# A second split chunk held in PSUM, singly signalled first replicas and a tower waited for by quarters, in a CIN and tower kernel

**Profile.** One profiled execution on the slowest core, in us unless ns is written; L12 is line 12 of the kernel. 1 busy time (PEld: TensorE's weight loads), 2 busy tenths in 40 slices (PEclk: granted clock), 3 DMA queues, 4 the chain that ended last, 5 costly groups with the idle time before them and its releaser, 6 DMA issues.

```text
span 1739.2 us, 27574 instructions
## 1 busy us (share of the span) xinstructions
PE 1673.5 (96%) x6870; PEld 1288.8 (74%) x6870; DVE 1549.0 (89%) x5160; ACT 1295.6 (74%) x4378; POOL 1490.4 (86%) x1106
## 2 busy tenths in 40 slices
PE   0599999999999999999999999999999999999999
PEld 0377777777777777777777777777777777777784
DVE  0599999999999999999999999999999999999982
ACT  1477777877877777787777777778777777877872
POOL 7897899999999999999999999999999977777771
PEclk9999999999999999999999999999999999999999
DMA  4521221221222122122122212212212221221100
GB/s 114 170 70 53 82 81 44 81 79 58 70 82 72 50 85 82 43 82 82 59 66 82 76 49 82 82 44 78 85 61 63 82 76 44 80 79 45 33 1 1
DMA packets 84371, 119.48 MB, mean 69 GB/s; under 512 B 13201, under 2 KB 34321, under 8 KB 84082
## 3 DMA queue, kind: packets, MB, share of 16 engines
q1 hardware_dynamic: 75586, 112.73, 20.3%
q0 software_dynamic: 8192, 4.21, 1.6%
q10 hardware_dynamic: 432, 0.79, 0.1%
HBM read 109.29 MB, written 8.39 MB: 68 GB/s over the span
## 4 chain that ended last, share of the span: by engine, by line
PE 96%; POOL 2%; DMA 1%; issue 1%; ACT 1%; DVE 0%; ACTq 0%; SPq 0%; DVEq 0%
PE ps L569 27%; PE ps L568 27%; PE ps L567 27%; PE ps L557 10%; POOL emb L239 2%; PE ps L561 1%; PE ps L551 1%; PE ps L550 1%; PE ps L553 1%; PE ps L640 1%; PE ps L600 0%; PE ps L599 0%; DMA x_rep<-x_by_field 0%; ACT scaled L335 0%; PE ps L648 0%
## 5 line engine op out<-in xcount | busy, mean ns | idle before, releaser
L335 ACT ACTIVATE scaled<-ps,emb 128x128 f32<-128x128 f32 x4096 | 1172.3, 374 | 352.6 <-PE ps L569 345.4
L485 DVE SCALAR_TENSOR_TENSOR acc<-ps,emb,acc 128x128 f32<-128x128 f32 x3328 | 959.5, 341 | 51.4 <-PE ps L569 43.9
L567 PE MATMUL ps<-w_lo,p_hi 128*128 128x512 f32 x2048 | 878.0, 429 | 3.3 <-DVE p_lo L457 1.5
L569 PE MATMUL ps<-w_hi,p_lo 128*128 128x512 f32 x2048 | 803.8, 392 | 0.0
L568 PE MATMUL ps<-w_hi,p_hi 128*128 128x512 f32 x2048 | 801.4, 391 | 0.0
L246 POOL TENSOR_TENSOR scaled<-scaled 128x1024 f32<-128x1024 f32 x256 | 615.6, 2405 | 120.5 <-ACT scaled L335 118.1
L567 PEld LDWEIGHTS ps<-w_lo,p_hi 128*128 128x128 f32 x2048 | 385.0, 188 | 130.8 <-issue 47.1
L568 PEld LDWEIGHTS ps<-w_hi,p_hi 128*128 128x128 f32 x2048 | 384.8, 188 | 123.3 <-issue 45.2
L569 PEld LDWEIGHTS ps<-w_hi,p_lo 128*128 128x128 f32 x2048 | 384.3, 188 | 84.3
L249 POOL TENSOR_TENSOR scaled<-scaled 128x512 f32<-128x512 f32 x256 | 330.6, 1291 | 20.1
L239 POOL DMA_INDIRECT emb<-table,ids_sb x256 | 266.2, 1040 | 49.7 <-issue 20.5
(11 more groups left out here) (52 smaller groups left out, 471.4 us busy)
## 6 DMA issues: line engine op xcount, KB each, us to landing
x_rep<-x_by_field SPq DMA_DIRECT2D x381, 256.0 KB
x_by_field<-x_t SPq DMA_DIRECT2D x128, 64.0 KB
emb<-table,ids_sb POOLq DMA_INDIRECT x256, 2.4
scaled<-filt SPq DMA_DIRECT2D x1, 2048.0 KB, 12.4
t_w<-w_top SPq DMA_DIRECT2D x2, 512.0 KB
x_rep<-x_by_field ACTq DMA_DIRECT2D x3, 256.0 KB
w_in<-filt SPq DMA_DIRECT2D x1, 384.0 KB, 3.8
w_in<-filt_t SPq DMA_DIRECT2D x1, 384.0 KB, 3.9
```

The source lines that it names most:

```text
L335: one = nc.scalar.activation(scaled[:, g % 3, H_BANK * c + j, :], ps[:, A_AT + n % A_RING, j * N2:(j + 1) * N2], ACT.Copy, scale=field_sca ...
L485: nc.vector.scalar_tensor_tensor(to, ps[:, D_AT + n % D_RING, j * N2:(j + 1) * N2], field_scalar(g, H_BANK * (A_BANKS + c) + j), before, A ...
L567: nc.tensor.matmul(to, p_hi[:, t % 2, cols], w1_lo[:, c, :], start=True, stop=False)
L569: return nc.tensor.matmul(to, p_lo[:, t % 2, cols], w1_hi[:, c, :], start=False, stop=True)
```

**Timings so far.**

| what | value |
|---|---|
| time, median of 3 runs | 1741.2 us (1741.07 to 1741.52) |
| time of the profiled execution, and its span | 1741.01 us, 1739.2 us |
| TensorE busy | 1673.5 us (96%) |
| VectorE busy | 1549.0 us (89%) |
| ScalarE busy | 1295.6 us (74%) |
| GpSimd busy | 1490.4 us (86%) |
| TensorE's wait for the first z1 chunk | 58.5 us, once |
| TensorE's waits in the tower (L640, for ScalarE) | 1.5 us, in 2 places |
| TensorE's waits for ScalarE's ring and VectorE's ring (L567) | 1.3 us and 0.3 us |
| one z1 product (L446), one low part of the half chunk (L452), mean | 679 ns, 723 ns |
| one high part (L315), mean | 647 ns |

**Computes.**

```python
e = jnp.stack([tbl_0[ids[:, 0]], ..., tbl_31[ids[:, 31]]], axis=1)    # 1024 x 32 fields x 32 dims
...
x0 = prev = e
for W in (filter_0, filter_1):              # 1024 -> 128 and 4096 -> 128
    z = jnp.einsum('bhd,bmd->bhmd', x0, prev)
    b, h, m, d = z.shape
    cur = jax.nn.relu(jnp.einsum('bpd,pn->bnd', z.reshape(b, h * m, d), W[0]))
    prev = cur
    outs.append(cur)
z = jnp.sum(jnp.concatenate(outs, axis=1), axis=-1)                   # 1024 x 256
h = jnp.concatenate([z, dense_ctx], axis=1)                           # 1024 x 272
h = jnp.maximum(h @ W_top1 + b_top1, 0.0)                             # 512
h = jnp.maximum(h @ W_top2 + b_top2, 0.0)                             # 256
y = h @ W_top3
```

**Modification.** The parts are independent. (1) Chunk 1 of the first layer is split like chunk 0 from the third tile on. VectorE writes its product over x in the PSUM bank, as the last of the five; ScalarE copies the high part from there into `z1_hi`, and VectorE (not GpSimd, as for chunk 0) subtracts to make the low part. The steps at which the pieces of a tile run are laid out anew. (2) The six replicas of the first tile have a semaphore each, and the two queues take them alternately. The second tile's `l1` chunks run between the first products for ScalarE instead of after them. (3) In the tower, `t2` waits for each quarter of the hidden layer by itself, and `t3` for each half; the first half's `t3` comes ahead of the second half's `t2`.

```diff
-SPLIT = 1
-LOW_POOL = 1
+SPLIT = 2
+IN_PSUM = 1
...
-L1_AT = {10: 1, 12: 2, 14: 3}
-L1_END = {0: 0, 2: 4}
-L1_ORDER = (1, 2, 3, 0)
+L1_AT = {9: 2, 11: 3, 13: 0, 15: 4}
+L1_END = {1: 1}
+L1_ORDER = (2, 3, 0, 4, 1)
 P_AT, SUM1_AT = 4, 5
-Z1_AT = {0: 0, 2: 1, 7: 2, 9: 3, 12: 4}
-HI_AT = {5: 0}
+Z1_AT = {2: 0, 3: 2, 6: 3, 8: 4, 9: 1}
+Z1_ORDER = (0, 2, 3, 4, 1)
+LOW_AT = 14
+HI_AT = {5: 0, 12: 1}
 LOW_AFTER = {2: 0}
-HALF_AT, R_AT, RELU_AT = 14, 15, 3
+HALF_HIGH_AT, HALF_AT = 10, 12
+R_AT, RELU_AT = 0, 3
...
-                            ).then_inc(rep_in[t % 2], 16)
+                            ).then_inc(rep_in[t % 2] if t else rep_first[n], 16)
+
+        def wait_replica(engine, t, n):
+            if t == 0:
+                engine.wait_ge(rep_first[n], 16)
+            else:
+                engine.wait_ge(rep_in[t % 2], 16 * REPS * ((t + 1) // 2 if t % 2 else t // 2))
...
             def place_r(t):
-                act.wait_ge(rep_in[t % 2], 16 * REPS * (t // 2 + 1))
+                wait_replica(act, t, 0)
                 if t >= 1:
                     act.wait_ge(z1_ready, Z1_OPS * t)
+                if t > SPLIT_FROM:
+                    act.wait_ge(z1_lo_dve, t - SPLIT_FROM)
...
-                nc.scalar.activation(z1_hi[:, n, :], z1[:, n, :], ACT.Copy).then_inc(z1_hi_ready, 1)
+                to, product = z1_hi[:, n, :], z1[:, n, :]
+                if n == IN_PSUM:
+                    to, product = to.rearrange("p (d g r) -> p d g r", d=D_TILE, g=GROUPS), by_dim(x_ps)
+                nc.scalar.activation(to, product, ACT.Copy).then_inc(z1_hi_ready, 1)
...
             def z1_chunk(t, n):
                 dve.wait_ge(r_ready, t + 1)
-                dve.wait_ge(rep_in[t % 2], 16 * REPS * (t // 2 + 1))
...
+                wait_replica(dve, t, 1 + n)
+                to = z1[:, n, :].rearrange("p (d g r) -> p g d r", d=D_TILE, g=GROUPS)
+                if n == IN_PSUM and t >= SPLIT_FROM:
+                    to = by_group(x_ps)
+                    dve.wait_ge(z1_ready, Z1_OPS * t + Z1_OPS - 1)
...
+            def z1_low(t):
+                dve.wait_ge(z1_hi_ready, SPLIT * (t - SPLIT_FROM) + IN_PSUM + 1)
+                rows = "p (d g r) -> p d g r"
+                nc.vector.tensor_tensor(z1_lo[:, IN_PSUM, :].rearrange(rows, d=D_TILE, g=GROUPS), by_dim(x_ps),
+                                        z1_hi[:, IN_PSUM, :].bitcast(F32).rearrange(rows, d=D_TILE, g=GROUPS),
+                                        ALU.subtract).then_inc(z1_lo_dve, 1)
...
+                elif n < SPLIT and t >= SPLIT_FROM:
                     pe.wait_ge(z1_hi_ready, SPLIT * (t - SPLIT_FROM) + n + 1)
+                    nc.tensor.matmul(to, w0_lo[:, n, :], z1_hi[:, n, :], start=first, stop=False)
+                    nc.tensor.matmul(to, w0_hi[:, n, :], z1_hi[:, n, :], start=False, stop=False)
+                    pe.wait_ge(z1_lo_dve if n == IN_PSUM else z1_lo_pool, t - SPLIT_FROM + 1)
+                    last = nc.tensor.matmul(to, w0_hi[:, n, :], z1_lo[:, n, :], start=False, stop=done)
                 else:
+                    pe.wait_ge(z1_ready, Z1_OPS * t + Z1_ORDER.index(n) + 1)
+                    last = nc.tensor.matmul(to, w0_in[:, 0, n, :], z1[:, n, :], start=first, stop=done)
...
-            for g in range(A_LEAD):
-                for c in range(A_BANKS):
-                    for_act(g, c)
-            for n in L1_AT.values():
-                l1(1, n)
+            between = dict(zip((2, 4, 5, 6), L1_AT.values()))
+            for n in range(A_LEAD * A_BANKS):
+                for_act(n // A_BANKS, n % A_BANKS)
+                if n in between:
+                    l1(1, between[n])
...
             def t2(half):
-                pe.wait_ge(t_act, 4 if half == 0 else 10)
                 for o in range(2):
                     for k in range(4):
+                        if o == 0:
+                            pe.wait_ge(t_act, 6 * half + k + 1)
...
+            t3(0)
             t2(1)
-            t3(0)
             t3(1)
```

More of the change, by code:

```diff
@@ L126, in build_dlrm, with by_group, by_dim @@
         s2_ps = ps[:, L1_BANK, 0:P]
+        x_ps = ps[:, R_BANK, :]
+        def by_group(columns):
+            return columns.rearrange("p (g d r) -> p g d r", g=GROUPS, d=D_TILE)
+        def by_dim(columns):
+            return columns.rearrange("p (g d r) -> p d g r", g=GROUPS, d=D_TILE)
         def chains_end(g):
@@ L143, in build_dlrm @@
         rep_in = [sem("rep_in_even"), sem("rep_in_odd")]
+        rep_first = [sem(f"rep_first_{n}") for n in range(SHIFTS + 2)]
         z1_ready = sem("z1_ready")
@@ L147, in build_dlrm @@
         z1_lo_pool = sem("z1_lo_pool")
+        z1_lo_dve = sem("z1_lo_dve")
         half_hi = sem("half_hi")
@@ L155, in build_dlrm @@
         l1_chunks = sem("l1_chunks")
-        l1_done = sem("l1_done")
         p_hi_ready = sem("p_hi_ready")
@@ L229, in _ @@
                     sp.wait_ge(z1_ready, Z1_OPS * (t - 1))
-                for n in range(REPS // 2 if t == 0 else REPS):
+                for n in range(0, REPS, 2 if t == 0 else 1):
                     replicate(sp, t, n)
@@ L257, in z1_low @@
             def z1_low(t, n):
-                pool.wait_ge(z1_hi_ready, SPLIT * (t - SPLIT_FROM) + n + 1)
+                pool.wait_ge(z1_hi_ready, SPLIT * (t - SPLIT_FROM) + 1)
                 nc.gpsimd.tensor_tensor(z1_lo[:, n, :], z1[:, n, :], z1_hi[:, n, :].bitcast(F32),
@@ L305, in place_r @@
             def place_r(t):
-                act.wait_ge(rep_in[t % 2], 16 * REPS * (t // 2 + 1))
+                wait_replica(act, t, 0)
                 if t >= 1:
                     act.wait_ge(z1_ready, Z1_OPS * t)
+                if t > SPLIT_FROM:
+                    act.wait_ge(z1_lo_dve, t - SPLIT_FROM)
                 nc.scalar.activation(ps[:, R_BANK, :], x_rep[:, t % 2, 0, :], ACT.Copy).then_inc(r_ready, 1)
             def z1_high(t, n):
-                act.wait_ge(z1_ready, Z1_OPS * t + n + 1)
+                act.wait_ge(z1_ready, Z1_OPS * t + Z1_ORDER.index(n) + 1)
                 if t > SPLIT_FROM:
-                    act.wait_ge(l1_chunks, SHIFTS * (t - 1) + L1_ORDER.index(n) + 1)
-                nc.scalar.activation(z1_hi[:, n, :], z1[:, n, :], ACT.Copy).then_inc(z1_hi_ready, 1)
+                    act.wait_ge(l1_chunks, Z1_OPS * (t - 1) + L1_ORDER.index(n) + 1)
+                to, product = z1_hi[:, n, :], z1[:, n, :]
+                if n == IN_PSUM:
+                    to, product = to.rearrange("p (d g r) -> p d g r", d=D_TILE, g=GROUPS), by_dim(x_ps)
+                nc.scalar.activation(to, product, ACT.Copy).then_inc(z1_hi_ready, 1)
             def half_high(t):
-                act.wait_ge(z1_ready, Z1_OPS * (t + 1))
+                act.wait_ge(z1_ready, Z1_OPS * t + Z1_ORDER.index(SHIFTS) + 1)
                 if t >= 1:
-                    act.wait_ge(l1_done, t)
+                    act.wait_ge(l1_chunks, Z1_OPS * (t - 1) + L1_ORDER.index(SHIFTS) + 1)
                 nc.scalar.activation(half_hl[:], z1[:, SHIFTS, :], ACT.Copy).then_inc(half_hi, 1)
             def relu1(t):
-                act.wait_ge(l1_done, t + 1)
+                act.wait_ge(l1_chunks, Z1_OPS * (t + 1))
                 if t >= 2:
@@ L344, in _ @@
             act.wait_ge(x_stored, 16 * STORES)
-            for n in range(REPS // 2, REPS):
+            for n in range(1, REPS, 2):
                 replicate(act, 0, n)
@@ L366, in _ @@
                         take_sum2(block_of(t) - 1)
+                    if step == R_AT and 0 < t < TILES - 2:
+                        place_r(t + 2)
                     if step in HI_AT and t + 2 < TILES:
                         z1_high(t + 2, HI_AT[step])
-                    if step == HALF_AT and t + 2 < TILES:
+                    if step == HALF_HIGH_AT and t + 2 < TILES:
                         half_high(t + 2)
-                    if step == R_AT and t + 3 < TILES:
-                        place_r(t + 3)
             def relu_t1(half, o):
@@ L380, in relu_t2 @@
                 for o in range(2):
-                    act.wait_ge(t_mm, 6 * half + 4 + o + 1)
+                    act.wait_ge(t_mm, 7 * half + 4 + o + 1)
                     nc.scalar.activation(hidden2[half][:, o, :], ps[:, TOP2_BANKS[o], :],
@@ L391, in _, with take_y @@
                 relu_t1(1, o)
-            relu_t2(1)
-            for half in range(2):
-                act.wait_ge(t_mm, 12 + half + 1)
+            def take_y(half):
+                act.wait_ge(t_mm, 11 + 3 * half)
                 nc.scalar.activation(y[0:1, half * COLS:(half + 1) * COLS], ps[0:1, Y_BANKS[half], :],
                                      ACT.Copy).then_inc(t_act, 1)
+            take_y(0)
+            relu_t2(1)
+            take_y(1)
         @block.vector
@@ L431, in _ @@
                                     ALU.subtract).then_inc(ctx_lo, 1)
-            def by_group(columns):
-                return columns.rearrange("p (g d r) -> p g d r", g=GROUPS, d=D_TILE)
```

(52 more changed lines are left out.)

**Effect.** Change in run time: -0.17%.

The changed kernel takes 1738.12 us, median of 20 runs (1737.26 to 1739.36), against 1741.05 us for the kernel before in 20 runs (1739.99 to 1741.95): a ratio of 0.9983, 95% interval 0.9977 to 0.9989. It is faster by 2.9 us, where 14 were forecast.

What follows compares the result with a forecast made beforehand. The prediction took TensorE to bound the main loop, busy for all 400.00 us shown. Gains of 10.5 us (split), 3 (start) and 1 (tower) summed to 14.5 us, so 1727 us, range 1721 to 1737.

Steps and rivals of the forecast that it cites:

- the crowded steps of VectorE: Main loop, steps 2 to 9: seven VectorE operations of 0.6 us while TensorE runs few chunks; hardly a wait expected.
- The lag: Main loop, steps 2 to 9: how far VectorE falls behind TensorE, counted as about 2 us.
- the room: Main loop: how far VectorE may fall behind before its ring of three banks makes TensorE wait, about 2.4 us.
- strongest counter-case: Main loop: VectorE overruns its ring in steps 2 to 9 by 0.3 us a tile, giving back 19 us; 1746 us.
- VectorE's whole load: Main loop, follow-up rival: VectorE has too much work wherever its operations stand; moving one product leaves 1738 us; no chance given.
- The split's gain: Main loop, TensorE: a chunk of 0.87 us becomes 0.70, saving 0.17 us a tile, 10.5 us over 62 tiles.
- The start: Before the main loop: single signals for the replicas let the first matmul begin some 3 us earlier; 3 us counted.
- The tower: End of the kernel: its 1.5 us of waits mostly go, a gain of 1 us.

**Why the prediction was wrong.**

The change gave 2.9 us where 14 were forecast, and 1738.12 us lies above the range of 1721 to 1737. The ratio of 0.9983 is a change within 0.2%, to which the prediction gave a chance of 0.06.

**Main cause: the crowded steps of VectorE.** The prediction counted that VectorE falls about 2 us behind in steps 2 to 9, that its ring of three PSUM banks allows about 2.4, and that TensorE hardly ever waits. This step failed. In 56 of the 62 tiles TensorE's product in step 9 waited for VectorE's multiply-adds of step 6, whose bank it takes over, and lost about 0.15 us: 8.8 us in all, most of the 10.2 that the split saved. Moving one VectorE product of 0.68 us from step 6 to step 7, behind those multiply-adds, with all else as it was, took the kernel from 1738.12 to 1729.85 us and the tile from 25.52 to 25.37 us; the weight loads' idle time for VectorE fell from 21.1 to 2.1 us.

**How the count was off.** The lag was sized right and the room was not. Over tiles 4 to 59 of the changed kernel's timelines, in the median, the time from the start of a product's last matmul to the end of VectorE's last multiply-add on it grows from 1.61 us in step 1 to 3.61 in step 6: by 2.0 us, as counted. But the bank must be free when the *weight load* of the product that takes it over is due, and that is 3.40 us after that matmul's start (in step 5 the lag is 3.34, and the weight load starts 0.06 later). So the room is 3.40 - 1.61 = 1.8 us and not 2.4. The matmul itself is due 0.23 us after its weight load, which would make 2.0; the rest of the error in the 2.4 stays open. In one tile of the changed kernel's trace the weight load would have started at 1010.56 us and started at 1010.83, right after the last multiply-add of step 6 had ended at about 1010.78.

The Trainium skill, "TensorE: Matmul & The Clock Gate", section "Architectural detail: the array is 16× 32×32, not 1× 128×128", says that TensorE's queue can pull weight loads ahead of matmuls in flight. The trace agrees: undisturbed weight loads of 0.19 us run under the matmul before. Here the late release takes away that head start. The prediction named this failure as its strongest counter-case, at 0.3 us a tile and 1746 us; it was about 0.15 us.

**VectorE's whole load was not the cause.** With the subtraction for the low part left out, VectorE was busy for 375.67 us in 400, less than the 376.61 before the change, yet the kernel took 1737.85 us and its tile 25.51. With the one product moved it was busy for 385.82 us, and TensorE did not wait.

**The split's gain was right.** An fp32 chunk of 0.87 us became three matmuls of 0.70: forecast 62 x 0.17 = 10.5 us. With the one product moved, and the wait gone, the main loop is 1624.16 - 1613.95 = 10.2 us shorter than before the change, and a tile 25.53 - 25.37 = 0.16 us. The Trainium skill, "FP8 and Floating Point Precision", section "TensorE Precision Notes", has true fp32 as four passes through the array. The trace agrees: 0.87 us is nearly four times the 0.23 of one fp32r matmul, and three of those in its place save 0.17.

**The start was wrong too.** Of the 3 us forecast 0.5 came. The first matmul did begin 2.5 us earlier after the issue of the first replicas (7.35 instead of 9.88 us). The second tile's replicas did not come earlier (x of the second tile placed after 17.79 us, before the change after 17.14), and ScalarE waited 4.05 us for them and TensorE 3.27 us for ScalarE; the forecast had said that these replicas come one after the other, and then not subtracted it. Still TensorE's first product for VectorE was 1.84 us ahead (28.34 instead of 30.18 us). What the forecast left out is GpSimd: the first multiply-add adds to GpSimd's first sum, which was ready 29.99 us after the first issue, before the change 30.27, and the multiply-add followed 0.11 us later. GpSimd's additions began 25.39 us after the first issue, right behind its gathers for the second block of samples, although ScalarE had the four banks that they need scaled after 23.23 us. Placing the second tile's x behind two banks of ScalarE's products removed ScalarE's wait, and the kernel took 1738.17 us, nothing gained: TensorE waited 2.46 us for that tile's first product, and the first multiply-add again stood 0.11 us behind GpSimd's sum. That this sum is the limit is read from the traces; no run moved it.

**The tower** gave 1.74 us (35.76 to 34.02 from the last product to the end) where 1 was forecast: its waits of 1.5 us for ScalarE are gone. The cause of the other 0.2 us is open.

With 10.2 us for the split, 1.7 for the tower and nothing sure for the start, the forecast would have been near 1729 us, which is what the kernel with the product moved took. The first issue itself came 1.24 us later in the profiled execution of the changed kernel (49.91 against 48.67 us); it waits for the gathered embeddings, which the change does not touch, so no cause is read into that; in the traces of the three further kernels it lay between 48.72 and 49.65.

**What to carry to other kernels.**

When work is hung on fixed steps, an engine's average idle time says little: count its lag step by step, and compare it with the ring up to the moment at which the *weight load* of the reusing matmul would start, not the matmul. A table with a margin of tenths of a microsecond should be spread out first; here one operation moved by one step was worth 8.3 us. And a start that begins earlier gains only as far as the last of the chains that the main loop waits for: here the second tile's replicas, and GpSimd's gathers and first sum.

**What the runs showed of the hardware that was not expected.**

In one tile of the changed kernel, a weight load that started 0.27 us late cost the matmuls 0.16 us, though its own matmul started only 0.04 us late. So the list of TensorE's waits had 0.7 us for VectorE's ring where the distances between matmul starts gave 8.8 us in all; the idle time of the weight loads (21.1 us) is the row that shows it.

In the kernel with the second tile's x placed later, TensorE was busy for 0.55 us of the 3 us from 66 to 69, and the granted clock was 0.63 in the next 3 us: a part of them at the lower level of 1.2 GHz, with fp32r matmuls 0.42 to 0.43 us apart (70.47, 70.89 and 71.32) instead of 0.23. With the product moved TensorE was busy for 1.21 us of the same 3 us, and the clock was 0.50 in the next 3; in the changed kernel it was busy for 0.14 us, and the clock stayed at 1.00. So the busy time of this stretch does not tell which execution loses the clock; what made the difference was not tried. Over a whole run the granted clock was 0.998 or 0.999 in 16 of the changed kernel's 20 runs, and 1.000 in all 19 runs of the kernel before that were made with the experiments.
